# First self-attention staged by head group, with its projections and the first LayerNorms reordered

## The diff under test

- The 16 maxima of an item are taken group by group (8 and 8), and each group has its own `mcols` and `mt`; units 0 to 3 of an item wait for group 0 alone, units 4 to 7 for group 1.
- The list is reordered: the first LayerNorm is finished ahead of the context's; the projections of head groups 0 and 1 come first, the value projection, the context's keys and the second half's queries later, between maxima; each group's units stand among the next group's maxima; the cross-attention's first query projection stands behind the last values of the self-attention.
- There is one semaphore for each of the four key moves of a pair, and a maximum waits for its own head's alone. GpSimd clears `k_m` from the end of the first LayerNorm on, pair 0 first.
- `fill` steps are added from the start to the first MoE.
- A Newton step for a single tile uses scalar_tensor_tensor with an AP operand in the place of tensor_scalar.

```diff
--- before.py
+++ after.py
@@ -68,7 +68,12 @@
 
 def n_max(a):
 
-    return {0: 2 * HT * GH, 1: 2 * HT, 2: 2 * HALVES * GH, 3: 2}[a]
+    return {0: HT * GH, 1: 2 * HT, 2: 2 * HALVES * GH, 3: 2}[a]
+
+
+def max_groups(it):
+
+    return [it + (g,) for g in range(2)] if it[0] == 0 else [it]
 
 
 def n_units(a):
@@ -91,40 +96,46 @@
 COUNTED = ("max", "unit", "av", "fc1", "fc2", "wsplit", "wload", "fill")
 
 ORDER = """
-    resid 0 0; resid 0 1; norma sa; normb sa; norma ctx; normc sa; turn sa; normb ctx; normc ctx; kproj 0 1 0;
-    turn ctx; kproj 0 0 0; qproj 0 1 0; kproj 0 1 1; maskr; qproj 0 0 0; ckproj 0; vproj 0; kproj 0 0 1; qproj 0 0 1;
-    qproj 0 1 1; max 0 0 1 *6; max 0 0 0 *16; max 0 0 1; mcols 0 0 0; max 0 0 1; mt 0 0 0; max 0 1 0 *2; unit 0 0 0;
-    max 0 0 1 *2; unit 0 0 0; max 0 0 1 *2; unit 0 0 0; max 0 0 1; unit 0 0 0; max 0 1 0 *2; unit 0 0 0; max 0 1 0;
-    max 0 0 1; av 0 0 0; max 0 0 1 *2; unit 0 0 0; max 0 1 0; mcols 0 0 1; unit 0 0 0; max 0 1 0 *2; av 0 0 0;
-    mt 0 0 1; unit 0 0 0; max 0 1 0 *2; av 0 0 0; max 0 1 0; unit 0 0 1; max 0 1 1; max 0 1 0; unit 0 0 1; max 0 1 0;
-    max 0 1 1; unit 0 0 1; max 0 1 0; av 0 0 0; max 0 1 0; oev 0 0 0; max 0 1 0; unit 0 0 1; max 0 1 1; unit 0 0 1;
-    mcols 0 1 0; max 0 1 1; av 0 0 1; max 0 1 1 *2; unit 0 0 1; mt 0 1 0; max 0 1 1; unit 0 0 1; max 0 1 1;
-    unit 0 0 1; max 0 1 1; av 0 0 1; max 0 1 1; unit 0 1 0 *2; max 0 1 1 *3; av 0 0 1; max 0 1 1; unit 0 1 0;
-    max 0 1 1 *2; unit 0 1 0; otr 0 0 0; mcols 0 1 1; av 0 0 1; oev 0 0 1; unit 0 1 0 *2; wsplit; otr 0 0 1;
-    av 0 1 0; aturn 0 0; mt 0 1 1; unit 0 1 0 *2; wsplit; oproj 0 0; norma caq 0; normb caq 0; wsplit *2; av 0 1 0;
-    unit 0 1 1 *2; av 0 1 0; unit 0 1 1; av 0 1 0; oev 0 1 0; wsplit *2; unit 0 1 1; normc caq 0; turn caq 0;
-    unit 0 1 1; otr 0 1 0; av 0 1 1; qproj 1 0 0; qproj 1 0 1; unit 0 1 1 *2; av 0 1 1; max 1 0 0 *2; wsplit *2;
-    unit 0 1 1; qzero; max 1 0 0 *2; mcols 1 0 0; av 0 1 1; max 1 0 1 *2; av 0 1 1; oev 0 1 1; max 1 0 1 *2;
-    otr 0 1 1; mt 1 0 0; resid 1 0; mcols 1 0 1; aturn 0 1; cvproj 0; mt 1 0 1; oproj 0 1; watt 2; unit 1 0 0 *2;
-    unit 1 0 1; av 1 0 0; oev 1 0 0; unit 1 0 1; norma caq 1; normb caq 1; normc caq 1; turn caq 1; otr 1 0 0;
...
+    norma sa; normb sa; normc sa; turn sa; fill 4; norma ctx; fill 1; normb ctx; normc ctx; kproj 0 0 0; qproj 0 0 0;
+    kproj 0 0 1; fill 3; qproj 0 0 1; kproj 0 1 1; kproj 0 1 0; max 0 0 0 0; turn ctx; max 0 0 0 0; maskr;
+    max 0 0 0 0; fill 1; max 0 0 0 0 *2; fill 1; max 0 0 0 0 *2; resid 0 0; resid 0 1; max 0 0 0 0; fill 3;
+    mcols 0 0 0 0; fill 2; max 0 0 0 1; mt 0 0 0 0; max 0 0 0 1 *3; unit 0 0 0; vproj 0; unit 0 0 0; max 0 0 0 1;
+    fill 2; max 0 0 0 1; unit 0 0 0; max 0 0 0 1 *2; fill 2; unit 0 0 0; mcols 0 0 0 1; max 0 0 1 0; av 0 0 0;
+    mt 0 0 0 1; max 0 0 1 0 *2; unit 0 0 0; max 0 0 1 0; unit 0 0 0; max 0 0 1 0 *2; av 0 0 0; max 0 0 1 0 *2;
+    mcols 0 0 1 0; qproj 0 1 0; unit 0 0 0; av 0 0 0; mt 0 0 1 0; max 0 0 1 1 *3; unit 0 0 1; max 0 0 1 1;
+    unit 0 0 0; max 0 0 1 1 *2; unit 0 0 1; max 0 1 0 0; max 0 0 1 1; av 0 0 0; oev 0 0 0; max 0 0 1 1; max 0 1 0 0;
+    mcols 0 0 1 1; ckproj 0; unit 0 0 1 *2; av 0 0 1; max 0 1 0 0; mt 0 0 1 1; max 0 1 0 0 *2; unit 0 0 1 *2;
+    max 0 1 0 0 *2; wsplit; av 0 0 1; max 0 1 0 0; mcols 0 1 0 0; qproj 0 1 1; max 0 1 0 1 *2; unit 0 0 1 *2;
+    av 0 0 1; mt 0 1 0 0; max 0 1 0 1 *2; unit 0 1 0; max 0 1 0 1; unit 0 1 0; max 0 1 0 1 *2; av 0 0 1; oev 0 0 1;
+    max 0 1 0 1; max 0 1 1 0; mcols 0 1 0 1; unit 0 1 0 *2; max 0 1 1 0 *2; av 0 1 0; mt 0 1 0 1; max 0 1 1 0 *3;
+    unit 0 1 0; max 0 1 1 0; unit 0 1 0; max 0 1 1 0; mcols 0 1 1 0; wsplit; av 0 1 0; wsplit; max 0 1 1 1;
+    unit 0 1 0; max 0 1 1 1; unit 0 1 0; mt 0 1 1 0; max 0 1 1 1; av 0 1 0; max 0 1 1 1 *2; wsplit; max 0 1 1 1;
+    wsplit; unit 0 1 1 *2; max 0 1 1 1 *2; av 0 1 0; oev 0 1 0; wsplit; mcols 0 1 1 1; otr 0 0 0; otr 0 0 1;
+    unit 0 1 1; mt 0 1 1 1; wsplit; unit 0 1 1 *2; av 0 1 1; aturn 0 0; unit 0 1 1 *2; oproj 0 0; av 0 1 1; wsplit;
+    unit 0 1 1; av 0 1 1 *2; oev 0 1 1; norma caq 0; normb caq 0; normc caq 0; turn caq 0; qproj 1 0 0; qproj 1 0 1;
+    fill 13; max 1 0 0; fill 1; otr 0 1 0; resid 1 0; max 1 0 0 *2; fill 4; max 1 0 0; max 1 0 1 *3; mcols 1 0 0;
+    qzero; fill 3; otr 0 1 1; max 1 0 1; mt 1 0 0; fill 3; mcols 1 0 1; aturn 0 1; fill 1; cvproj 0; mt 1 0 1;
+    oproj 0 1; watt 2; unit 1 0 0; fill 3; unit 1 0 0; unit 1 0 1 *2; oev 1 0 0; av 1 0 0; norma caq 1; normb caq 1;
+    fill 2; normc caq 1; turn caq 1; fill 3; otr 1 0 0; qproj 1 1 0; qproj 1 1 1; av 1 0 1; otr 1 0 1; fill 3;
+    max 1 1 0; max 1 1 1; fill 4; max 1 1 0; oev 1 0 1; max 1 1 0 *2; mcols 1 1 0; aturn 1 0; max 1 1 1; fill 3;
+    max 1 1 1; fill 2; max 1 1 1; mt 1 1 0; fill 4; mcols 1 1 1; oproj 1 0; mt 1 1 1; unit 1 1 0 *2; fill 3;
+    unit 1 1 1 *2; av 1 1 0; norma moe 0; oev 1 1 0; normb moe 0; normc moe 0; turn moe 0; turn ctx1; otr 1 1 0;
+    av 1 1 1; oev 1 1 1; otr 1 1 1; fc1 0 0; fill 2; route 0 0; fc1 0 0; rgate 0 0; aturn 1 1; fill 3; fc1 0 0 *2;
+    fill 3; oproj 1 1; gturn 0 0; fc2 0 0; fill 4; fc2 0 0; norma moe 1; normb moe 1; normc moe 1; fc1 0 0 *2;
...
 """
 
 
@@ -158,7 +169,7 @@
 SPLIT = numbered("kproj", "qproj", "ckproj")
 EXPS = numbered("rsoft", "rgate")
 ACCUMULATED = [s for s in PLAN if s[0] in ("fc2", "gbias")]
-OEVS_BEFORE = {s: sum(o[0] == "oev" for o in PLAN[:i]) for i, s in enumerate(PLAN) if s[0] == "fill"}
+ITEMS_ENDED = {s: sum(o[0] == "av" and o[-1] == n_av(o[1]) - 1 for o in PLAN[:i]) for i, s in enumerate(PLAN) if s[0] == "fill"}
 MLO = {s: i for i, s in enumerate(s for s in PLAN if s[0:2] == ("turn", "moe"))}
 
 
@@ -247,7 +258,8 @@
         vpads_ready, rows_ready = sem("vpads_ready"), sem("rows_ready")
         xhat_ready, hi_ready, res_ready, mlo_ready = sem("xhat_ready"), sem("hi_ready"), sem("res_ready"), sem("mlo_ready")
         kcm_ready, mcols_ready = sem("kcm_ready"), sem("mcols_ready")
-        zeros_ready, k_moved = [[sem(f"{n}{gp}") for gp in range(2)] for n in ("zeros_ready", "k_moved")]
+        zeros_ready = [sem(f"zeros_ready{gp}") for gp in range(2)]
+        k_moved = [[sem(f"k_moved{gp}{j}") for j in range(GH)] for gp in range(2)]
         qzero_ready = sem("qzero_ready")
         wide_written, wide_done, av_done, o_ready = sem("wide_written"), sem("wide_done"), sem("av_done"), sem("o_ready")
         w1_loaded = [sem(f"w1_loaded{i}") for i in range(RAW)]
@@ -348,7 +360,7 @@
                     for j in range(GH):
                         rj = slice(R * j, R * (j + 1))
                         sp.dma_start(k_m[rj, 2 * gp:2 * gp + 2, j, :].bitcast(f32),
-                                     k_st[gp][rj, :, :].bitcast(f32)).then_inc(k_moved[gp], 16)
+                                     k_st[gp][rj, :, :].bitcast(f32)).then_inc(k_moved[gp][j], 16)
                 elif s[0] == "wsplit":
                     e = s[1]
                     if e == 0:
@@ -390,8 +402,8 @@
             pool.memset(ctxT[:, :, :], 0.0)
             pool.memset(m_cols[:, :, :, :].bitcast(f32), 0.0).then_inc(pads_ready, 1)
             pool.memset(vc_aug[0][:, :, :], 0.0)
-            pool.wait_ge(xhat_ready, ORD["normc", "ctx"] + 1)
-            for gp in (1, 0):
+            pool.wait_ge(xhat_ready, ORD["normc", "sa"] + 1)
+            for gp in (0, 1):
                 for g in range(2):
                     pool.memset(k_m[:, 2 * gp + g, :, :].bitcast(f32), 0.0).then_inc(zeros_ready[gp], 1)
             pool.memset(v_aug[:, :, :, :], 0.0)
@@ -623,17 +635,17 @@
                               start=True, stop=True).then_inc(bank_written, 1)
                 elif s[0] == "max":
 
-                    a, h, gp, m = s[1:]
+                    a, h, gp, m = s[1:4] + s[-1:]
                     if m == 0:
                         wait_done(pe, ("qproj", a, h, gp))
                         if not is_self(a):
                             pe.wait_ge(kcm_ready, GH * (ORD["ckproj", a // 2] + 1))
                     q0 = queries(a, h).start
                     if is_self(a):
-                        t, g, j = m // (2 * GH), m // GH % 2, m % GH
+                        t, g, j = (m // GH, s[4], m % GH) if a == 0 else (m // (2 * GH), m // GH % 2, m % GH)
                         if a == 0:
-                            if m == 0:
-                                pe.wait_ge(k_moved[gp], 16 * GH)
+                            if m < GH:
+                                pe.wait_ge(k_moved[gp][j], 16)
                             pe.matmul(bank[:, :], q[a][:, 2 * gp + g, q0 + t * 128:q0 + (t + 1) * 128],
                                       k_m[:, 2 * gp + g, j, :], start=True, stop=True).then_inc(bank_written, 1)
                         else:
@@ -652,18 +664,19 @@
                                   kc_m[a // 2][:, 2 * gp + g, :, :], start=True, stop=True).then_inc(bank_written, 1)
                 elif s[0] == "fill":
 
-                    if OEVS_BEFORE[s]:
```

(59 more changed lines are left out.)

## What the kernel has to compute

```python
q = _ln(latents, sa_ln_g, sa_ln_b)
x = latents + _mha(q, q, sa_in_w, sa_in_b, sa_out_w, sa_out_b)     # first self-attention
qc = _ln(x, ca_q_ln_g, ca_q_ln_b)
kv = _ln(tokens, ca_kv_ln_g, ca_kv_ln_b)                           # tokens: the context
x = x + _mha(qc, kv, ca_in_w, ca_in_b, ca_out_w, ca_out_b)         # cross-attention
return _fuse_moe(x, moe_ln_g, moe_ln_b, router_w, ...)             # 8 experts, 2 per token

# _mha, for 16 heads of 8:
scores = jnp.einsum('bhqd,bhkd->bhqk', q, k) / jnp.sqrt(jnp.float32(dh))
attn = jax.nn.softmax(scores, axis=-1)
out = jnp.einsum('bhqk,bhkd->bhqd', attn, v)
```

## The kernel as it stood

| | |
|---|---|
| median of 3 runs | 261.81 us (261.35 to 262.05) |
| profiled execution | 261.62 us; span 259.8 us on the slowest core (257.2 to 259.8) |
| TensorE busy | 226.0 us (87%) |
| VectorE busy | 158.7 us (61%) |
| ScalarE busy | 129.9 us (50%) |
| GpSimd busy | 44.7 us (17%) |

### Its profile

The page is one execution under the profiler, slowest core; times in us unless marked ns, Lnnn a source line. Parts: engine busy times, 40 slices in busy tenths (PEclk is TensorE's granted clock), DMA queues, the critical chain, the costliest instruction groups (busy, mean ns, idle before and its releaser), DMA issues. The chain is left out here.

```text
span 259.8 us, 4863 instructions; the slowest of 8 cores (257.2 to 259.8 us)
## 1 busy us (share of the span) xinstructions
PE 226.0 (87%) x1784; PEld 183.5 (71%) x1784; DVE 158.7 (61%) x520; ACT 129.9 (50%) x245; POOL 44.7 (17%) x67
## 2 busy tenths in 40 slices
PE   5694898999999987888999999999689986886891
PEld 5592445766776755566899999999578775665791
DVE  5564998899866397585451345574689434445225
ACT  2185001657778837347965575912217821416950
POOL 2099777700000031001000100000000421001000
PEclk9998555799999999979999999999979999999997
DMA  6913765400000003000200132832000000000000
GB/s 125 292 69 82 171 220 197 140 3 0 4 0 3 0 5 101 0 0 4 69 34 1 44 120 83 221 104 81 1 0 3 0 3 0 3 0 3 3 0 10
DMA packets 7391, 14.28 MB, mean 55 GB/s; under 512 B 883, under 2 KB 1736, under 8 KB 7368
## 3 DMA queue, kind: packets, MB, share of 16 engines
q1 hardware_dynamic: 7368, 13.97, 18.4%
HBM read 12.86 MB, written 0.07 MB: 50 GB/s over the span
## 5 line engine op out<-in xcount | busy, mean ns | idle before, releaser
L522 ACT ACTIVATE P<-ps_sc 128x1024 f32<-128x1024 f32 (+2 forms) x46 | 43.6, 985 | 39.1 <-PE ps_sc L706 38.9
L945 DVE TENSOR_REDUCE m_raw<-ps_ring 128x1 f32<-128x512 f32 (+1 forms) x96 | 52.4, 594 | 6.8 <-PE ps_ring L637 3.6
L532 ACT ACTIVATE P<-ps_sc,cols 128x256 f32<-128x256 f32 (+1 forms) x96 | 33.5, 450 | 22.5 <-PE ps_sc L808 19.4
L821 PE MATMUL ps_ring<-w,P 128*128 128x128 f32 x320 | 38.2, 275 | 0.0
L821 PEld LDWEIGHTS ps_ring<-w,P 128*128 128x128 f32 x320 | 36.9, 192 | 0.2
L637 PE MATMUL ps_ring<-k_m,q 128*128 128x512 f32 x64 | 30.2, 576 | 4.4 <-DVE q L902 4.3
L1073 DVE SCALAR_TENSOR_TENSOR x<-ps_ring,comb,x 128x128 f32<-128x128 f32 x39 | 12.2, 347 | 28.8 <-PE ps_ring L821 27.3
L479 ACT ACTIVATE hi_part<-ps_ring,cols 128x256 fp32r<-128x256 f32 (+2 forms) x40 | 17.9, 523 | 18.3 <-PE ps_ring L586 9.1
L637 PEld LDWEIGHTS ps_ring<-k_m,q 128*128 128x128 f32 x64 | 14.4, 241 | 14.6 <-issue 7.1
L706 PEld LDWEIGHTS ps_sc<-q,k_m 128*128 128x128 f32 x128 | 19.6, 203 | 3.8 <-ACT P L522 1.0
L706 PE MATMUL ps_sc<-q,k_m 128*128 128x256 f32 x128 | 21.9, 302 | 0.0
(11 more groups left out here) (152 smaller groups left out, 368.4 us busy)
## 6 DMA issues: line engine op xcount, KB each, us to landing
w<-in_w SPq DMA_DIRECT2D x24, 256.0 KB, 3.3
watt<-in_watt SPq DMA_DIRECT2D x4, 512.0 KB, 5.6
w_raw<-in_w SPq DMA_DIRECT2D x8, 256.0 KB, 3.2
k_m<-k_st SPq DMA_DIRECT2D x8, 128.0 KB, 2.4
rows<-in_rows SPq DMA_DIRECT2D x1, 896.0 KB, 9.1
watt<-in_watt SPq DMA_DIRECT2D x4, 128.0 KB, 5.4
w_raw<-in_mask SPq DMA_DIRECT2D x2, 256.0 KB, 9.4
x<-in_x SPq DMA_DIRECT2D x1, 256.0 KB, 2.8
```

Source lines behind the costliest of these rows:

```text
L522: act.activation(P[t % PRING][0:p, :, 0:w], ps_sc[t % 2][0:p, :, 0:w], ACT.Exp, scale=float(HD) ** -0.5, **hidden_keys).then_inc(wide_done, 1)
L532: ins = act.activation(dst, src, ACT.Gelu, bias=col(COL_B1 + (L * E + e) * NC + c))
L821: ins = pe.matmul(bank[:, i * 128:(i + 1) * 128], hidden(P[t % PRING], L, c)[:, i * 128:(i + 1) * 128], w, start=c == 0, stop=c == NC - 1)
L945: dve.tensor_reduce(m_raw[i % 2][:, t, g, j:j + 1], bank[:, 0:S if a == 0 else S // HALVES], AX.X, ALU.max).then_inc(bank_done, 1)
```

## On the chip

Change in run time: +0.34%.

The kernel after takes 262.44 us (median of 18 runs) against 261.48 us before: a ratio of 1.0034, 95% interval 1.0019 to 1.0049. It is slower by a third of a per cent. The ratio leaves out one disturbed run of each kernel (276.85 and 275.55 us, with a die at a lower clock).

A forecast was written before the change was run, and what follows sets the result against it. The prediction took VectorE's reductions to set the pace from the first maxima, with TensorE full later. Its terms -8, -4, +3.5, +1 and +0.5 summed to -7, with perhaps 1 back from the clock -8: 253.8 us, range 248 to 258.5.

The forecast's parts named there:

- The start: Way to the self-attention's first maximum: both VectorE waits go, first maximum near 18.5 us in place of 26.66, -8 us.
- The overlap by groups: First self-attention: units follow 8 maxima, not some 24; TensorE half free, deferred projections take most back: -4 us.
- Fills: Start to first MoE: the 80-odd fill matmuls mostly fall into waits, +1 us.
- column steps: Self-attention: twice as many column steps and transpositions hide behind units, +0.5 us.
- The entry: Into the cross-attention: query projections and maxima, before under the last units, come after them and stand open, +3.5 us.
- The clock in the cross-attention: Cross-attention: the clock staying up there perhaps gives 1 us back, -1.
- The strongest way to the other side: Whole attention: TensorE limits, start's gain 3 us as key moves queue, open hand-over costs 6: 265 us; slower given 0.06.

## Looking back

### Why the forecast of 253.8 us was wrong

The forecast was 253.8 us, 8 us faster, from six terms. The kernel after took 1.0034 of the time before (262.44 against 261.48 us). The main cause is the self-attention: its first maximum came 7.5 us earlier, but with the same entry into the cross-attention in it, it ended only 3.2 us earlier, where the forecast had a start of 8 us and an overlap of 4, less some 1.5 for fills and column steps. VectorE, whose maxima were to leave TensorE half free, didn't set the pace, and TensorE had next to no slack to give. What was left of the lead went to the entry, which now stands open behind the last values (2.2 us), and to what follows (1.3 us).

The middle column is the kernel after with the entry put back under the last units of the self-attention, as before (0.8% faster than before). Starts in us, medians of the eight cores:

| start of | before | entry put back | after |
|---|---|---|---|
| first reduction of a maximum | 26.7 | 19.3 | 19.2 |
| evacuation of the last self-attention output | 93.5 | 90.3 | 84.2 |
| exp of the first cross-attention unit | 97.9 | 94.6 | 96.8 |
| end | 258.9 | 256.5 | 259.1 |

The last column alone misleads: the self-attention did end 9.3 us earlier, and the way from its last output to the first cross-attention unit grew from 4.4 to 12.6 us, by 8.2. But 4.8 us of TensorE's work in that way only moved, out of the self-attention, which ended earlier for it. Without that work the two are 4.5 and 3.4 us by subtraction, and 3.2 and 2.2 us by the run with the entry put back.

Point by point:

- **The start, forecast -8: right as to the first maximum, wrong as a gain of the stage.** The first maximum was forecast at 18.5 us; its matmul started at 18.86 us on the slowest core, and the first reduction came 7.5 us earlier in the median. But the second half's query projections, the value projection and the context's keys, 4.2 us of TensorE (2.1, 1.1 and 1.0), stood ahead of it before and now stand behind it. With the start alone moved forward in the kernel before, the first reduction came 7.6 us earlier, the self-attention ended 2.5 us later, and the kernel took 1.0% longer.
- **The overlap by groups, forecast -4 with the deferred projections: the step that failed.** The first score unit did come 17.0 us earlier (27.4 against 44.4 us), but the last maximum came 1.2 us later (73.8 against 72.6 us), and with the same entry in it the way from first reduction to last output was 71.0 us, before 66.8: 4.2 longer, not 4 shorter. The forecast let VectorE set the pace and TensorE be half free among the first 16 maxima. Two readings speak against it. With half of each reduction left out in the kernel after, the last maximum came only 2.2 us earlier and the span was 1.7 us shorter, while VectorE stood idle for a third of the time. And TensorE counted as busy for all of the 50 us from the first unit to the last output in the kernel before, and for 54.7 of 56.8 us after: the units that moved forward took the place of other work there. A rough estimate from busy times gives the same: of the 7.5 us of the start, the deferred projections take 4.2 and the 11 fills 2.8, and the matmuls of the maxima give 2.7 back (30.2 us before, 27.5 with the entry put back). That TensorE is what limits the stage fits with the 6.1 us by which it grew when 4.8 us of TensorE's work came back into it; how much of it is waiting by the order of the list isn't shown.
- **The entry, forecast +3.5: about right as a net cost, though not for the reason given.** It was sized by its matmuls and maxima, as work that was hidden and now stands open. But that work wasn't hidden for free: moved out, it shortened the self-attention. What is lost is waiting in a chain over three engines: TensorE projects for 1.97 us, the splits follow on ScalarE and VectorE, which waits 3.58 us, then come eight maxima at 0.4 us, columns and transposition, and the first unit's matmul 11.9 us after the output's evacuation (96.27 less 84.41). Putting the entry back gained 2.2 us at the first cross-attention unit and 2.6 us of the span. The price depends on what stands about it: with the entry put behind the last values in the kernel before, and nothing else changed, that unit came 6.5 us later and the kernel took 2.4% longer, with a granted clock of 0.70 behind the gap.
- **Why the entry can't start sooner: an item that was ready stood in line.** The first half's second output was out of PSUM at 60.7 us, but its LayerNorm started at 80.8 us (before 78.9), since the list puts it behind the last maxima and nearly all units. No run moves it forward, so what that would give isn't shown.
- **Fills, forecast +1: the sign stays open.** Without the 72 late fills the kernel took 1.0024 of the time before, which can't be told from 1.0034 with them, while the first cross-attention unit came 1.2 us later; without the 11 early ones it took 1.0051, with intervals that overlap too. They are worth about what they cost, through the clock: on the slowest cores the granted clock without them was 0.50 in 25 to 30 us and in 108 to 120 us, in the place of 0.97 and 1.00 with them. The Trainium skill, TensorE: Matmul & The Clock Gate, What's actually happening, has it that the low clock is the default and activity lifts it; these traces agree.
- **The clock in the cross-attention, forecast -1: the clock stayed up, the gain did not come.** From the first to the fifth cross-attention unit it took 16.0 us, before 14.9, at a clock of 1.00 throughout, where two of the eight cores before, the slowest among them, fell to 0.72 in 108 to 114 us. Without the 72 fills it was 15.9 us, so the new order is more likely the reason than the fills. The layer-0 MoE took 57.8 us from first to last gelu (before 56.9). No run puts the old order back there, so this stays open.
- **The strongest way to the other side had the mechanism.** It had TensorE as the limit over the whole attention, 3 us left of the start and 6 us for the open hand-over with its fills. With the same work, 3.2 us was left, though not because key moves queued: the first maximum came on time. The hand-over's net cost was 2.2 us, so its 265 us was too high.

What the counter-runs don't settle is how much of the entry's waiting can be had back: the entry put back made the self-attention itself end 6.1 us later, 1.3 more than the work moved into it.

### What to carry to other kernels

Before counting an earlier first instruction or a new overlap as a gain, ask what the engine that carries the stage will do in the time won. Here it had no free time, and steps moved from ahead of the first maximum to behind it took back most of the early start. When a stage seems to end earlier, subtract the work that was moved out of it; here 4.8 of 9.3 us. The best check is a kernel in which the stage holds the same work as before. And when steps are lifted out from under a stage's last work, price the waits of the whole chain to the next stage's first useful instruction, over every engine on it: look for data that is ready (here at 60.7 us) and used much later (80.8 us).

### What the runs showed of the hardware

- Matmuls that nobody reads cost about what they gave. Among the first maxima, 11 of them went with a granted clock of 0.97 in 25 to 30 us on the slowest core, where without them it was 0.50, and 32 matmuls ran in the place of 19; in the one profiled execution of each the self-attention ended 1.3 us earlier with them, and the times (1.0034 and 1.0051 of the time before) can't be told apart.
- TensorE can show busy for 9.88 of 10 us with 18 matmuls of 512 columns at a clock of 0.50, and for 9.95 us with 87 of mixed shapes at 1.00. The clock and the count beside the busy time tell them apart.
- A Newton step on one column by scalar_tensor_tensor with a column operand took 0.21 to 0.22 us, where tensor_scalar with two column operands took 0.27 us.
